# Q and K projected with the weights stationary, two halves of the heads in separate blocks for the rotation

**Profiler page.** The page is one execution under the profiler, slowest core; times in us unless marked ns, Lnnn a source line. Parts: engine busy times, 40 slices in busy tenths (PEclk is TensorE's granted clock), DMA queues, the critical chain, the costliest instruction groups (busy, mean ns, idle before and its releaser), DMA issues. The chain is left out here.

```text
span 3012.4 us, 56738 instructions
## 1 busy us (share of the span) xinstructions
PE 2933.8 (97%) x20474; PEld 2213.0 (73%) x20474; DVE 2286.2 (76%) x5291; ACT 2123.3 (70%) x4002; POOL 559.2 (19%) x575
## 2 busy tenths in 40 slices
PE   7999999989999999999999999999999999999998
PEld 6887788866666787777777777777777777777765
DVE  6444444189989555888888888888888888888756
ACT  2211211099999312999999999999999999999875
POOL 1220121033322000212112121212121121212022
PEclk9999999999999999999999999999999999999999
DMA  5343444278777596312212122213121121212051
GB/s 186 113 147 115 136 131 132 77 188 195 188 181 174 171 276 203 71 36 57 49 44 62 36 71 67 71 36 71 36 60 47 45 62 36 71 36 60 23 149 78
DMA packets 304756, 300.22 MB, mean 100 GB/s; under 512 B 16160, under 2 KB 233440, under 8 KB 304224
## 3 DMA queue, kind: packets, MB, share of 16 engines
q1 hardware_dynamic: 304480, 296.59, 36.6%
HBM read 204.25 MB, written 92.27 MB: 98 GB/s over the span
## 5 line engine op out<-in xcount | busy, mean ns | idle before, releaser
L1300 PE MATMUL d_T<-feed_ident,d_prob 128*128 128x128 f32 x6144 | 838.3, 273 | 1.4 <-ACT d_PT L1404 0.8
L1393 ACT ACTIVATE d_prob<-d_prob,dsmall_nmax 128x1608 f32<-128x1608 f32 x512 | 836.1, 1633 | 0.6 <-DVE dsmall_nmax L1460 0.6
L1300 PEld LDWEIGHTS d_T<-feed_ident,d_prob 128*128 128x128 f32 x6144 | 732.8, 141 | 57.3 <-issue 11.9
L1404 ACT ACTIVATE d_PT<-d_T 128x512 f32<-128x512 f32 x1024 | 596.1, 594 | 149.7 <-PE d_T L1300 148.7
L1460 DVE CUSTOM_DVE_ANT_0 d_prob<-d_SC,cross_mask 128x804 f32<-128x804 f32 x512 | 508.8, 994 | 173.4 <-PE d_SC L1283 173.4
L1460 DVE CUSTOM_DVE_ANT_0 d_prob<-d_SC,cross_mask,dsmall_nmax 128x804 f32<-128x804 f32 x512 | 535.6, 1046 | 0.1
L1322 PE MATMUL ffn_O<-d_PT,near_V 128*32 128x512 f32 x3072 | 408.7, 604 | 0.0
L773 ACT ACTIVATE b_prob<-b_prob,b_nmax 128x128 f32<-128x128 f32 (+3 forms) x512 | 284.6, 563 | 99.5 <-DVE b_nmax L818 96.6
L1471 DVE COPY d_PT<-d_T 128x512 f32<-128x512 f32 x512 | 351.1, 686 | 4.7 <-PE d_T L1300 4.7
L1283 PE MATMUL d_SC<-cross_K,feed_Q 128*128 128x402 f32 x1024 | 320.3, 394 | 4.3 <-DVE dsmall_nmax L1460 3.9
L1283 PE MATMUL d_SC<-cross_K,qs_Q 128*128 128x402 f32 x1024 | 319.7, 393 | 0.0
(11 more groups left out here) (200 smaller groups left out, 4251.7 us busy)
## 6 DMA issues: line engine op xcount, KB each, us to landing
cross_kraw<-in_ctxT SPq DMA_DIRECT2D x128, 201.0 KB, 3.7
a_wraw<-in_wqkvT SPq DMA_DIRECT2D x48, 512.0 KB, 6.0
qk_hi<-a_st_hi SPq DMA_DIRECT2D x64, 256.0 KB, 2.4
qk_lo<-a_st_lo SPq DMA_DIRECT2D x64, 256.0 KB, 2.3
a_x<-in_x SPq DMA_DIRECT2D x16, 512.0 KB, 4.4
v_dram<-a_vst SPq DMA_DIRECT2D x32, 256.0 KB, 2.3
feed_K<-qk_hi SPq DMA_DIRECT2D x32, 256.0 KB, 7.0
feed_K<-qk_lo SPq DMA_DIRECT2D x32, 256.0 KB, 7.0
```

Of the source, the lines that this page charges most:

```text
L1300: last = nc.tensor.transpose(T[:, b, c * P:(c + 1) * P], prob[:, n % RING, (4 * g + c) * P:(4 * g + c + 1) * P], ident[:, :])
L1393: nc.scalar.activation(prob[:, n % RING, :], prob[:, n % RING, :], ACT.Exp, bias=nmax[:, s, 1, n:n + 1], scale=-1.0, accum_out=rsum[:, s, ...
L1404: nc.scalar.activation(PT[:, qt % 2, 4 * g:4 * g + 4, j * P:(j + 1) * P], T[:, slot_of(use), :].rearrange("p (c t) -> p c t", t=P), ACT.Co ...
```

**Old kernel.**

- time, median of 3 runs: 3019.37 us (3013.74 to 3021.86)
- the profiled execution's own time: 3014.33 us
- its span: 3012.4 us
- TensorE matmul busy: 2933.8 us, 97%
- TensorE weight load busy: 2213.0 us, 73%
- VectorE busy: 2286.2 us, 76%
- ScalarE busy: 2123.3 us, 70%
- GpSimd busy: 559.2 us, 19%
- granted TensorE clock, mean: 0.996

**Computes.**

```python
def _L0_attn_ref(x, wq, wk, wv, wo):
    B, T, C = x.shape                      # 4, 512, 1024
    n_head = 32
    h = C // n_head                        # 32
    def proj(w):
        y = jnp.einsum('btc,dc->btd', x, w)
        return y.reshape(B, T, n_head, h).transpose(0, 2, 1, 3)
    q, k, v = (proj(wq), proj(wk), proj(wv))
    sin, cos = _rope_tables(T, h, x.dtype)
    q = _apply_rope(q, sin, cos)           # x * cos + concat(-x[h/2:], x[:h/2]) * sin
    k = _apply_rope(k, sin, cos)
    scores = jnp.einsum('bnth,bnsh->bnts', q, k) * (1.0 / math.sqrt(h))
    ...                                    # causal softmax, times v, times wo

x = x + _L0_attn_ref(_layernorm(x, axis=-1), ...)
x = x + _L0_xattn_ref(_layernorm(x, axis=-1), ctx_1024, ctx_1024, 0, mask_SxS2_ff0)
x = x + _L0_ffn_ref(_layernorm(x, axis=-1), ...)
```

**Modification.**

- The rows of Wq and Wk are reordered on the host: in each group of 8 heads, the first 16 rows of all heads make one block of 128, and the last 16 rows another.
- A slot of Q or K has 128 rows of such weights stationary and 512 tokens moving. It gives one block already transposed (rows of a head on the partitions, tokens along the free axis). Two slots make a pair: the first halves and the second halves of 8 heads.
- Rotation is done for a pair after its second slot, with four VectorE operations, and one GpSimd operation for each block. The four transposes of each slot of Q and K are gone, as is their PSUM tile. The high and low parts are split from SBUF, and the stores write whole rows of 512 tokens in place of 128.
- The first half takes V first (4, 5, 0, 1, 2, 3). The norms and transposes of the second half of x are moved from slots 0 to 7 of step 5 to slots 3 to 7 of step 5 and slots 0 to 2 of step 6. The table of the rotation is loaded later.

```diff
--- before.py
+++ after.py
@@ -143,24 +143,27 @@
     PC = CC // PARTS
     STEPS = 2 * NJ
     SLOTS = [(J, t) for J in range(STEPS) for t in range(HT)]
+    KINDS = [4, 5, 0, 1, 2, 3] + [0, 1, 2, 3, 4, 5]
+    HALF_AT = 3
+    SCALE = (-1.0 / D ** 0.5, 1.0)
     FEED_AT = len(SLOTS) - HT
     k = Kit(nc, "a", LOW_AT)
     ident = feed.ident
...
     x_in, st_out, v_out, w_in = [x_in0, x_in1], [st_out0, st_out1], [v_out0, v_out1], [w_in0, w_in1, w_in2, w_in3]
 
     def tiles_before(J, t, roped_):
 
-        return sum((j % NJ < NR) == roped_ for j, m in SLOTS[:J * HT + t])
+        return sum((KINDS[j] < NR) == roped_ for j, m in SLOTS[:J * HT + t])
 
     def rope_tile(J, t):
 
-        return tiles_before(J, t, True) if J % NJ < NR else None
+        return tiles_before(J, t, True) if KINDS[J] < NR else None
 
     def behind(J, t):
 
@@ -168,15 +171,17 @@
             return None
         j, m = SLOTS[J * HT + t - 1]
         r = rope_tile(j, m)
-        return None if r is None else (j, m, r)
+        return None if r is None or r % 2 == 0 else (r - 1, r)
 
     def norm_in(J, t):
 
 
         if J == 0 and t + 2 < HT:
             return t + 2
-        if J == NJ - 1:
-            return HT + t
+        if J == NJ - 1 and t >= HALF_AT:
+            return HT + t - HALF_AT
+        if J == NJ and t < HALF_AT:
+            return NT - HALF_AT + t
         return None
 
     def half_stored(sp):
@@ -199,8 +204,7 @@
     xn = k.sb("xn", [P, 2, C])
     qcos = k.sb("qcos", [P, 2, 512])
     qsin = k.sb("qsin", [P, 2, 512])
-    qr = k.sb("qr", [P, 2, 512])
-    rope_sb = k.sb("rope", [P, 2, 2, QT, D])
+    rope_sb = k.sb("rope", [P, 2, S])
     stats = k.sb("stats", [P, 2, 6])
     mv = k.sb("mv", [P, 2, 2])
     veps = k.sb("veps", [P, 2])
@@ -211,11 +215,11 @@
     wraw = k.sb("wraw", [P, CC, 512])
     WH = k.sb("WH", [P, 2, CC, 512], F32R)
     WL = k.sb("WL", [P, 2, CC, 512], F32R)
-    st_hi = k.sb("st_hi", [P, 2, 4, P], F32R)
-    st_lo = k.sb("st_lo", [P, 2, 4, P], F32R)
+    st_hi = k.sb("st_hi", [P, 2, S], F32R)
+    st_lo = k.sb("st_lo", [P, 2, S], F32R)
     vst = k.sb("vst", [P, 2, 512])
     Tx = k.ps("Tx", [P, CC, P])
-    T = k.ps("T", [P, 2, 4, P])
+    k = Kit(nc, "a", 0, BANKS - 4)
     M = k.ps("M", [P, 4, 512])
 
     @block.sync
@@ -232,21 +236,20 @@
                 wait(sp, wlo_ready, (J - 1) * PARTS + p + 1)
                 rows = slice(p * PC * P, (p + 1) * PC * P)
                 sp.dma_start(wraw[:, p * PC:(p + 1) * PC, :],
-                             wqkvT[rows, (J % NJ) * 512:(J % NJ + 1) * 512]
+                             wqkvT[rows, KINDS[J] * 512:(KINDS[J] + 1) * 512]
                              .rearrange("(c p) n -> p c n", p=P)).then_inc(w_in[p], 16)
 
         def store(J, t):
-            h, j = J // NJ, J % NJ
+            h, j = J // NJ, KINDS[J]
             b = h * 2 + t // QT
             if j < NR:
-                kq, cols, r = j // 2, (j % 2) * 512, rope_tile(J, t)
-
-                row = (kq * B + b) * C + cols
+                kq, part, r = j // 2, t % 2, rope_tile(J, t)
+
+                row = (kq * B + b) * C + (j % 2) * 512 + t % QT // 2 * 2 * P
                 for ready, buf, dst in ((shi_ready, st_hi, qk_hi), (slo_ready, st_lo, qk_lo)):
                     sp.wait_ge(ready, r + 1)
-                    sp.dma_start(dst[row:row + 512, (t % QT) * P:(t % QT + 1) * P]
-                                 .rearrange("(c p) t -> p c t", p=P),
-                                 buf[:, r % 2, :, :].bitcast(F32)).then_inc(st_out[r % 2], 16)
+                    sp.dma_start(dst[row:row + 2 * P, :].rearrange("(p two) t -> two p t", two=2)[part],
+                                 buf[:, r % 2, :].bitcast(F32)).then_inc(st_out[r % 2], 16)
             else:
                 n = tiles_before(J, t, False)
                 sp.wait_ge(v_ready, n + 1)
@@ -258,30 +261,31 @@
         load_x(0)
         sp.dma_start(ident[:, :], ident_d).then_inc(const_in, 16)
         load_x(1)
-        sp.dma_start(rope_sb[:, :, :, :, :], rope).then_inc(const_in, 16)
         load_w(0)
         for n, (J, t) in enumerate(SLOTS):
             u = norm_in(J, t)
             if u is not None and u < HT:
                 load_x(u)
 
-            if J == NJ - 1 and t == 0:
+            if J == NJ - 1 and t == 1:
                 load_x(HT)
-            if J == NJ - 1 and t + 1 < HT:
-                load_x(HT + t + 1)
+                load_x(HT + 1)
+            if u is not None and HT < u < NT - 1:
+                load_x(u + 1)
             if n == 0:
                 load_w(1)
+                sp.dma_start(rope_sb[:, :, :], rope).then_inc(rope_in, 16)
             if t == 5 and J + 2 < STEPS:
                 load_w(J + 2)
-            if n >= 2:
-                store(*SLOTS[n - 2])
+            if n >= 3:
+                store(*SLOTS[n - 3])
             if n == FEED_AT:
                 half_stored(sp)
                 sp.dma_start(feed.causal[:, :], causal_d).then_inc(feed.causal_in, 16)
                 load_heads(sp, feed, 0, feed.Q0, feed.K0, qk_hi, qk_lo)
                 load_values(sp, feed, 0, feed.V0, v_dram)
-        store(*SLOTS[-2])
-        store(*SLOTS[-1])
+        for n in (-3, -2, -1):
+            store(*SLOTS[n])
 
     @block.gpsimd
     def _(pool):
@@ -298,13 +302,12 @@
             u = norm_in(J, t)
             if u is not None:
                 power(u)
-            r = rope_tile(J, t)
-            if r is not None:
-                pool.wait_ge(ab_ready, r + 1)
-
-                wait(pool, rt_ready, r - 1)
-                nc.gpsimd.tensor_tensor(out=qr[:, r % 2, :], in0=qcos[:, r % 2, :],
-                                        in1=qsin[:, r % 2, :], op=ALU.add).then_inc(roped, 1)
+            last = rope_tile(J, t)
+            if last is not None and last % 2:
+                for r, op in ((last - 1, ALU.subtract), (last, ALU.add)):
+                    pool.wait_ge(ab_ready, r + 1)
+                    nc.gpsimd.tensor_tensor(out=qcos[:, r % 2, :], in0=qcos[:, r % 2, :],
+                                            in1=qsin[:, r % 2, :], op=op).then_inc(roped, 1)
 
     @block.scalar
     def _(act):
@@ -320,15 +323,15 @@
             act.wait_ge(xt_ready, u + 1)
             if u >= HT:
 
-                act.wait_ge(mm_done, (NJ - 1) * HT + u - HT + 1)
+                act.wait_ge(mm_done, (NJ - 1) * HT + (u - HT) // QT * QT + QT)
             nc.scalar.activation(XH[:, :, (u % HT) * P:(u % HT + 1) * P], Tx[:, :, :],
                                  ACT.Copy).then_inc(xhi_ready, 1)
 
         def shi(r):
-            act.wait_ge(rt_ready, r + 1)
+            act.wait_ge(roped, r + 1)
 
             wait(act, st_out[r % 2], r // 2 * 32)
-            nc.scalar.activation(st_hi[:, r % 2, :, :], T[:, r % 2, :, :], ACT.Copy).then_inc(shi_ready, 1)
+            nc.scalar.activation(st_hi[:, r % 2, :], qcos[:, r % 2, :], ACT.Copy).then_inc(shi_ready, 1)
 
         xhi(0)
         split_w(0, range(2))
@@ -338,9 +341,8 @@
             u = norm_in(J, t)
             if u is not None:
                 xhi(u)
-            before = behind(J, t)
-            if before:
-                shi(before[2])
+            for r in behind(J, t) or ():
+                shi(r)
             if J == 0 and t == 2:
                 split_w(1)
             if t == HT - 1 and J + 2 < STEPS:
@@ -379,28 +381,25 @@
             nc.vector.tensor_tensor(out=XL[:, :, cols], in0=Tx[:, :, :], in1=XH[:, :, cols].bitcast(F32),
                                     op=ALU.subtract).then_inc(xlo_ready, 1)
 
-        def rotate(J, t, r):
-
-            s, kq = r % 2, J % NJ // 2
-
-            wait(dve, roped, r - 1)
-            heads = M[:, (J * HT + t) % 4, :].rearrange("p (h d) -> p h d", d=D)
-            cos = rope_sb[:, kq, 0, t % QT, :].unsqueeze(1).broadcast_to([P, 16, D])
-            sin = rope_sb[:, kq, 1, t % QT, :].unsqueeze(1).broadcast_to([P, 16, D])
-            oc = qcos[:, s, :].rearrange("p (h d) -> p h d", d=D)
-            os = qsin[:, s, :].rearrange("p (h d) -> p h d", d=D)
-            nc.vector.tensor_tensor(out=oc, in0=heads, in1=cos, op=ALU.mult)
-            for lo, hi in ((0, 16), (16, 0)):
-                last = nc.vector.tensor_tensor(out=os[:, :, lo:lo + 16], in0=heads[:, :, hi:hi + 16],
-                                               in1=sin[:, :, lo:lo + 16], op=ALU.mult)
-            last.then_inc(ab_ready, 1)
+        def rotate(J, n, r):
+
+            scale = SCALE[KINDS[J] // 2]
+            first, second = M[:, (n - 1) % 4, :], M[:, n % 4, :]
+            cos, sin = rope_sb[:, 0, :], rope_sb[:, 1, :]
+            wait(dve, slo_ready, r - 1)
+            dve.wait_ge(mm_done, n + 1)
+            for s, near, far in ((0, first, second), (1, second, first)):
+                nc.vector.scalar_tensor_tensor(out=qcos[:, s, :], in0=near, scalar=scale, in1=cos,
+                                               op0=ALU.mult, op1=ALU.mult)
```

(62 more changed lines are left out.)

**Predicted.** The prediction took TensorE to bound stage a, where the change acts. Its terms, -29 for transposes, -2 at the start and +6 in the middle, gave -25 us: 3019 to 2994 us, between 2984 and 3005.

**Outcome.** The kernel now needs 0.89% less time.

The kernel after takes 2989.79 us (median of 5 runs, 2986.13 to 2992.97); the kernel before, timed beside it, 3017.64 us (5 runs, 3012.66 to 3021.86). The ratio is 0.9911, 95% interval 0.9897 to 0.9924: some 27 us less. The profiled executions span 3012.4 us before and 2990.5 us after. That is only 21.9 us apart, since the profiled execution of after is one of its slower ones (2992.28 us, where the median is 2989.79) and that of before one of the faster (3014.33 us, where the median is 3017.64). Of the missing microseconds 4 are behind the last transpose of stage d, in a part that the change does not touch: from 2800 us on TensorE was granted 1.00 before and 0.96 after.

The account below looks back on a forecast made before the run.

Parts of the forecast that it names:

- TensorE's order decides, and what leaves it is worth its full time: Stage a: TensorE bounds it, VectorE idles 193.8 us waiting; work leaving TensorE's queue moves the end one for one.
- The price of a group of four transposes: Stage a, behind each of 64 slots: 0.45 us in starts, less than 0.60 us busy; 29 us saved.
- At the start 2 us were to be saved: Start of stage a: V first gives VectorE a copy instead of a rotation between two norms; 2 us, an estimate.
- In the middle 6 us net were to be lost: Middle of stage a: moved norms stall or delay TensorE, while its former 6.5 us wait mostly goes; net loss 6 us.
- a stall behind the norm of tile 13: After step 5: norm queued behind rotation, subtraction and weight split, 12.6 us against 0.9 + 5.4 us of TensorE work; 6 us.
- the seven other norms: Middle of stage a: they share VectorE with rotations of 2.8 us and lose about 1 us each, 6 in all.
- those 6.5 us: Middle of stage a: TensorE's existing 6.5 us wait was to mostly go, since x is loaded earlier.
- The sum: Whole kernel: -29 - 2 + 6 = -25 us, from 3019 to 2994 us.
- the large term: Stage a: 29 us saved by removing the four transposes behind each of 64 slots.
- The strongest rival to a gain, a chain of norms that stalls TensorE by 35 us: Around steps 5 and 6: stall 35 us rather than 12, time about 3017 us; within 0.3% was given 0.06.

**Why the prediction was right in direction and size, and where two of its steps missed.**

**The cause.** TensorE bounds the projection stage, and the change takes four 128x128 fp32 transposes behind each of 64 Q/K slots out of its queue. With only these transposes left out of the kernel before (Q and K are then stored untransposed), it took 2990.0 us, ratio 0.9914 (0.9899 to 0.9929); the whole change gives 2989.8 us, 0.9911 (0.9897 to 0.9924). With dummy transposes put back into the kernel after, in the same places and with nothing waiting for them, it took 3016.8 us, ratio 1.0004 (0.9995 to 1.0014). So the transposes are worth 26 to 28 us either way, and all the rest of the change (stationary and moving operands swapped, rotation by pairs, parts split from SBUF, store rows of 2 KB in place of 512 bytes, V first) comes to nothing that the times can tell from zero.

**TensorE's order decides, and what leaves it is worth its full time: held.** VectorE waited for projection matmuls before nearly every slot, 193.8 us in all before the cosine products alone. In the two stretches without norms of x the slots went from 5.93 to 5.44 us, and these stretches shrank by 12.7 and 12.9 us.

**The price of a group of four transposes: predicted 0.45 us from the starts of the matmuls around them, 29 us for 64.** Two pairs of slots in a row are 11.87 us apart with the dummy transposes put back and 10.88 without, so a group costs 0.495 us, 31.7 us for 64. Over the whole kernel putting them back gave only 27 to 28 us, because in the steps where TensorE waits for norms anyway part of the transposes was hidden or cost less: 16 groups added 4.8 us there, not 7.9. The undersized price and the cheaper groups nearly cancel, and so the term came out right to 1 to 3 us. Taking the 0.60 us of busy time that the profile gives a group would have made 38 us. The Trainium skill, "Trainium Kernel Development and Optimization", section "Performance Expectations", calls matmul busy time a bad metric for how close a kernel is to roofline, because matmuls are pipelined. The traces agree that it overstates what a group takes: 0.60 us busy, 0.495 us of distance.

**At the start 2 us were to be saved: this step failed.** The reasoning was that VectorE has a copy in place of a rotation between two norms. Two waits for the DMA queue stood against it. The load of x tile 3 now stood in the queue behind the rotation table, which had grown to 512 KB and moved there. VectorE waited 2.01 us for that tile, TensorE 2.12 us, and the slot behind the wait took 8.03 us at a mean granted clock of 0.79, where 6.57 us at the full clock is usual. And with V first a copy waits until an earlier store of V has left the buffer; in the kernel after one did so for 3.81 us, and TensorE waited 0.76 us for the norm behind it:

```profile
60.68 0.69 DVE L425 COPY a_vst<-a_M 128x512 f32<-128x512 f32 x1 [3.81 <-DMA v_dram<-a_vst]
```

With only the transposes left out, step 0 (the first eight slots) ended at 75.8 us, where the kernel before has 77.5; 2 us less would be 74. The kernel after ended it at 77.7 us. The run with dummy transposes put back, whose step 0 is the same code, ended it at 75.6, and the run with the table loaded later, where the wait for x was gone, at 74.9. So V first saved 0.9 us and not 2, and the table took 0.7 to 2.8 us of it back. The diff said that the table's load moves; the prediction looked at the engines' work and not at what stands ahead of x and V in the queue.

**In the middle 6 us net were to be lost (6 in a stall behind the norm of tile 13, 6 by the seven other norms, less the 6.5 us that TensorE waited there before): the stall came, the net loss was sized too large.** The chain was there as described: VectorE's rotation, a subtraction, the split of the weights, then the norm of tile 13, whose rows were ready at 313.9 us. TensorE waited for it:

```profile
302.57 1.09 PE L442 MATMUL a_Tx<-feed_ident,a_xn 128*128 128x128 f32 x8 [1.22 <-DVE a_xn L374]
314.00 1.22 PE L442 MATMUL a_Tx<-feed_ident,a_xn 128*128 128x128 f32 x5 [4.84 <-DVE a_xn L374]
...
322.54 1.09 PE L442 MATMUL a_Tx<-feed_ident,a_xn 128*128 128x128 f32 x8 [0.33 <-DVE a_xn L374]
```

4.84 us of wait instead of 6, and then a slot of 8.2 us at a mean granted clock of 0.79 (the window below), so with the clock it did cost 6.5. Two other terms were sized wrongly. The other seven norms were to lose 6 us together, and TensorE waited 3.3 us for them. And the kernel before lost more here than its 6.5 us of waiting: its own first stall (3.54 us) was followed by a slot of 9.1 us, 2.5 more than usual. First the window of before, then that of after (window, length, busy us and instructions of PE, PEld, DVE, ACT, POOL, then granted clock, DMA share, GB/s):

```profile
273.00:282.40 9.40, 9.06 (x32) 7.52 (x33) 4.47 (x8) 1.02 (x1) 0.55 (x1) 0.68 0.36 103
```

```profile
314.00:322.20 8.20, 8.20 (x32) 6.65 (x32) 4.51 (x8) 2.06 (x3) 0.55 (x1) 0.79 0.53 192
```

The prediction let those 6.5 us go because x is loaded earlier. They did go, but not for that reason: no norm waited for x there. The first stall came from the split of the next step's weights, behind which the norm of tile 8 stood on VectorE; the second (2.98 us) from a copy of V that waited for a store of V. The change moves the norm of tile 8 away from the split and has no copies of V in these steps. Both in VectorE's timeline of the kernel before:

```profile
265.55 4.63 DVE L356 TENSOR_TENSOR a_WL<-a_wraw,a_WH 128x1024 fp32r<-128x1024 f32 x4 [0.46 <-ACT a_WH L316]
270.09 0.69 DVE L364 BATCH_NORM_STATS2 a_stats<-a_x 128x6 f32<-128x512 f32 x1
...
313.21 0.69 DVE L424 COPY a_vst<-a_M 128x512 f32<-128x512 f32 x1 [4.62 <-DMA v_dram<-a_vst]
```

With only its transposes left out, the kernel before took 105.2 us for the two steps (16 slots) in which these norms lie. The kernel after took 105.7, and 106.8 in the run with the rotation table later, whose code there is the same. So the new placement of the norms costs 0.5 to 1.6 us net, not 6.

The two clock levels are 1.2 and 2.4 GHz, so a mean of 0.68 or 0.79 is a stretch spent partly at either. The Trainium skill, "TensorE: Matmul & The Clock Gate", section "What's actually happening", has the array at half rate after an idle time and at full rate once it has been busy again. These windows, 0.68 and 0.79 granted behind stalls of 3.54 and 4.84 us, agree. Not every wait brings it: behind the one of 2.98 us in the kernel before, 6.5 us ran at 1.00.

**The sum.** -29 - 2 + 6 was -25 us; -27.85 was measured between the medians. In the profiled executions, the projection stage became 27.7 us shorter: 30.1 by the transposes (the run with only them left out), less 1.9 at the start and 0.5 in the middle. The two missed steps have opposite signs: some 4 us worse than predicted at the start, 5.5 us better in the middle. The direction stood on the large term, and the closeness of the total owes something to luck.

**The strongest rival to a gain, a chain of norms that stalls TensorE by 35 us: did not come.** TensorE's waits for the eight norms in the middle are 8.1 us in all.

**Left open.** TensorE waits 3.0 us for the second set of K at the start of stage b where it waited 1.3 before; with only the transposes left out it was 2.6, so it is not owed to the new store rows alone; with the dummy transposes put back it was 3.0, so it is not owed to a shorter projection stage alone either. No run isolates it. Nor does a run isolate the single parts (operands, pairs, store rows) whose sum is near zero.

**What to carry to other kernels.**

When a matmul's result is transposed only for its next use, swap the stationary and the moving operand and let the projection write it transposed; the saving is the distance that the transposes add between matmul starts, not their busy time, and it counts in full only where that engine isn't waiting anyway. When a change moves or enlarges a load, write down which loads stand behind it in the queue at the moments when the bounding engine is fed. A stall of TensorE is to be priced with its tail, as a range: the work behind it at the lower granted clock cost here 1.5 to 2.5 us more after four waits of 2.1 to 4.9 us, and nothing after waits of 1.45 and 2.98 us. And a wait that goes is to be credited to what released it in the trace, not to the nearest edit.

**What the runs showed of the hardware that was not expected.**

- A wait of TensorE of 2.12 us was followed by a slot that took 1.5 us longer, one of 3.54 us by 2.5 us, and one of 4.84 us by 1.6 us; but in the kernel before a wait of 2.98 us had no such tail (the next transposes followed 6.58 us later). The tail does not grow in step with the wait, and it differs between executions of the same code: with only the table's load moved, the same wait for tile 13 was 4.86 us, and the slot behind it took 9.1 us (granted clock 0.68) where the kernel after has 8.2. First the kernel before, then the run with the table later:

```profile
318.19 1.09 PE L442 MATMUL a_Tx<-feed_ident,a_xn 128*128 128x128 f32 x8 [2.98 <-DVE a_xn L372]
324.77 1.09 PE L442 MATMUL a_Tx<-feed_ident,a_xn 128*128 128x128 f32 x8
```

```profile
311.21 1.97 PE L443 MATMUL a_Tx<-feed_ident,a_xn 128*128 128x128 f32 x8 [4.86 <-DVE a_xn L375]
320.32 1.04 PE L443 MATMUL a_Tx<-feed_ident,a_xn 128*128 128x128 f32 x8
```

- The split of the low part from SBUF took 1.09 us beside GpSimd's second addition and 0.69 us just after it. The same subtraction read from PSUM took 0.68 us in the kernel before. It costs nothing here, as VectorE waits for TensorE. Timeline of the kernel after:

```profile
231.47 2.53 POOL L309 TENSOR_TENSOR a_qcos<-a_qcos,a_qsin 128x512 f32<-128x512 f32 x2 [8.35 <-DVE a_qsin L394]
...
233.47 1.09 DVE L401 TENSOR_TENSOR a_st_lo<-a_qcos,a_st_hi 128x512 fp32r<-128x512 f32 x1 [0.88 <-ACT a_st_hi L334]
...
234.71 0.69 DVE L401 TENSOR_TENSOR a_st_lo<-a_qcos,a_st_hi 128x512 fp32r<-128x512 f32 x1 [0.15 <-ACT a_st_hi L334]
```
